# A kernel of attention and decaying traces: whole fp32 projections, and value products in quarters behind the row maxima

## The chip, the cores and the metric

The kernel runs as one program on all 8 cores of one Trainium2 chip; each core takes 2 of the 16 batches. The time is device microseconds (us) of the slowest core. The names used are PE (TensorE, matmul), PEld (its weight loads), DVE (VectorE), ACT (ScalarE), POOL (GpSimd) and SP (SyncE, which here only issues DMAs).

## The reference

Each batch has x (256 tokens x 256 channels, "prev") and a side input x2 of the same shape ("self"). Layer 0 is attention with 16 heads of 16 channels, layer 1 a gated mixture of decaying traces over time. Cut to what matters:

```
query = x2 + b_self;  key = [x + b_prev, x2 + b_self];  value = [x, x2]
q = query @ Wq + bq;  k = key @ Wk + bk;  v = value @ Wv + bv      (16 heads)
score_prev = q . k[prev] / 4, masked beyond the batch's length;  score_self = q . k[self] / 4
weights = softmax([score_prev, score_self]);  x1 = x + (weights @ v) @ Wo + bo
ctx = ema(x1); gated = x1 * sigmoid([x1, ctx] @ Wg + bg); mod = 0.5 + sigmoid(gelu(x1 @ Wn1) @ Wn2)
temporal = sum_d blend_d * ema_d(gated * mod_d)                     (16 traces)
out = x1 + layernorm(gelu(x1 @ Wsoma) * sigmoid(temporal @ Wtemp) @ Wout)
```

## The kernel before

The program is written by hand, engine by engine; every engine runs its instructions in the order in which they stand, and semaphores join them. Eight PSUM banks (two each of `m_bank`, `s_bank`, `o_bank`, `x_bank`) are shared by a list `uses`: a bank's next user waits until the one before it is read.

**Front.** Before the attention, five products per batch are made: q, k (`q_of`, `k_of`), the self key `ks`, the self value `vs` and the value `vp`. Each is `split_product` (L390): weights and inputs are cut into a top part (mask of the high bits, DVE, L898, copied by ACT, L703) and a rest (L903, or POOL, L1282), and rest x top, top x rest and top x top are summed, twelve matmuls of 256 columns in a reduced fp32 form. `WARM` = 7 and `WARM_LATER` = 5 matmuls on a constant tile (L411) stand ahead of them. The biases of `b_self` and `b_prev` come from products of one or two columns (`bias_product`). q and k are then brought to SBUF (L708) and split into three bf16 parts: ACT copies the high part (L714), DVE subtracts (L912), ACT copies the middle part, DVE makes the low part (L917). Six pairs of parts make a contraction of 96 rows, which SP's queue (and POOL's, for k's high part of batch 0) builds in `q_stack` and `k_stack` by 12 DMAs per batch.

**Row of maxima.** For each head one pass of scores (`max_scores`, L446) goes to one of two `m_bank`, and DVE reduces it to the row's maximum (`maximum`, L941). `top_parts` makes three bf16 parts of eight heads' maxima, PE turns them (`top_rows`, L455), ACT copies them (`top_copy`, L739), and SP's queue writes them into `q_stack` as three more rows. Only then can a head's second pass of scores, with the maximum subtracted (`scores`, L466), be made; ACT exponentiates it (`weights`, L753), and PE multiplies four heads at a time with the values (`values`, L479).

**Order on PE.** q0, k0, q1, k1, ks0, vs0, vp0, self scores 0, ks1, vs1; then the 16 maxima of batch 0, with vp1 (after head 3), self scores 1 (after head 5), the turned maxima (after head 11) and elsewhere one constant matmul (`filling`) between them; then for each head maxima of batch 1 and scores of batch 0; then scores of batch 1, with the first batch's output projection and layer 1 begun in between (`between`: sums, blend rows, output bias, attention out, hidden, input gate). After `values(1, 3)` comes the rest of layer 1 of both batches, the tail. Layer 1 and the tail use plain fp32 products (`projected`, L372, and L523): four matmuls of 256 columns, each of which the trace shows as two records.

Of the kernel before, what the change touches and what calls it, by code (L numbers as in the profile page):

```python
# [70 lines left out]
def build(nc, d, out):  # L71
    ctx = ExitStack()
    with ctx:
# [13 lines left out]
        counts = {"pe_max": H, "pe_top": 2, "pe_score": H, "pe_av": 4, "pe_on": 2, "pe_near": CH, "pe_far": 2, "pe_out": 2, "top_t_ready": 2, "probs_ready": H, "o_ready": 2, "max_ready": H, "top_chain": 12, "num_chain": 5, "mod_chain": 3, "near_prod": CH, "states_ready": 2, "norm_chain": 7, "near_added": CH - 1}  # L87
# [4 lines left out]
        def part_of(room, n):  # L92
# [5 lines left out]
        wq_parts, wk_parts, wv_parts = ([sb(f"w{n}_{part}", [P, NB, E], F32R) for part in ("top", "rest")]  # L98
                                        for n in "qkv")
# [11 lines left out]
        bias_q, bias_kp, bias_ks, bias_o = (sb(n, [P, NB]) for n in ("bias_q", "bias_kp", "bias_ks", "bias_o"))  # L111
# [23 lines left out]
        def col(name, n=0):  # L135
# [5 lines left out]
        x_parts, x2_parts = ([[sb(f"{n}_{part}{b}", [P, NB, T], F32R) for part in ("top", "rest")] for b in range(B)]  # L141
                             for n in ("x", "x2"))
# [29 lines left out]
        wq_bits, wk_bits, wv_bits = o_t[:, 0:NB, :], o_t[:, NB:2 * NB, :], temporal  # L172
# [16 lines left out]
        loaded_cols, loaded_wq, loaded_wk, loaded_wv, loaded_ident, loaded_mask, loaded_consts, loaded_rest, stack_consts = (  # L189
            sem(n) for n in ("loaded_cols", "loaded_wq", "loaded_wk", "loaded_wv", "loaded_ident", "loaded_mask", "loaded_consts",  # L190
                             "loaded_rest", "stack_consts"))
        x2_in, x_in, q_stacked, k_stacked, mask_stacked, max_stacked0, max_stacked1, stored = (
            pair(n) for n in ("x2_in", "x_in", "q_stacked", "k_stacked", "mask_stacked", "max_stacked_a",
# [5 lines left out]
        wq_cut, wk_cut, wv_cut, wq_copied, wk_copied, wv_copied, wq_rested, wk_rested, wv_rested = (  # L199
            sem(f"w{n}_{what}") for what in ("cut", "copied", "rested") for n in "qkv")  # L200
# [7 lines left out]
        x2_copied, x_copied = (pair(n) for n in ("x2_copied", "x_copied"))  # L208
        q_high, k_high, q_mid, k_mid = (sig(n) for n in ("q_high", "k_high", "q_mid", "k_mid"))
        q_ready, k_ready, v_ready, v_self_ready, self_score_ready, top_t_ready, self_p_ready, \  # L210
            probs_ready, o_ready, attn_t_ready, hid_ready, soma_ready, gate_g_ready, mod_th_ready, mod_n_th_ready, \
            mod_top_ready, gated_n_ready, gate_t_ready = (sig(n) for n in (
                "q_ready", "k_ready", "v_ready", "v_self_ready", "self_score_ready",
# [3 lines left out]
        x2_cut, x_cut, x2_rested, x_rested = (pair(n) for n in ("x2_cut", "x_cut", "x2_rested", "x_rested"))  # L217
# [16 lines left out]
        uses = [("bias_q", 0, o_bank[0], (set_up, 0, 4)), ("bias_k", 0, o_bank[1], (set_up, 0, DVE_BIAS)), ("q", 0, x_bank[0], (q_ready, 0, 1)),  # L234
                ("k", 0, x_bank[1], (k_ready, 0, 1)), ("ks", 0, s_bank[0], (self_prod_ready, 0, 1)),
                ("vs", 0, s_bank[1], (v_self_ready, 0, 1)), ("vp", 0, o_bank[1], (v_ready, 0, 1)),
                ("self", 0, o_bank[0], (self_score_ready, 0, 1)),
                ("q", 1, m_bank[0], (q_ready, 1, 1)), ("k", 1, m_bank[1], (k_ready, 1, 1))]
        uses += [(f"m{h}", 0, m_bank[h % 2], (max_ready, 0, h + 1)) for h in range(H)]
        uses += [("ks", 1, x_bank[0], (self_prod_ready, 1, 1)), ("vs", 1, x_bank[1], (v_self_ready, 1, 1)),  # L240
                 ("vp", 1, x_bank[0], (v_ready, 1, 1)), ("self", 1, x_bank[1], (self_score_ready, 1, 1)),
                 ("filling", 0, s_bank[1], (v_self_ready, 0, 1)), 
                 ("top0", 0, x_bank[0], (top_t_ready, 0, 1)), ("top1", 0, x_bank[1], (top_t_ready, 0, 2))]
        uses += [(f"a{h}", 0, s_bank[h % 2], (probs_ready, 0, h + 1)) for h in range(H)]
        uses += [(f"m{h}", 1, m_bank[h % 2], (max_ready, 1, h + 1)) for h in range(H)]
        uses += [("av0", 0, o_bank[0], (o_ready, 0, 1)), ("av1", 0, o_bank[1], (o_ready, 0, 2)),
                 ("top0", 1, x_bank[0], (top_t_ready, 1, 1)), ("top1", 1, x_bank[1], (top_t_ready, 1, 2)),
                 ("blend", 0, x_bank[0], (set_up, 0, DVE_NEAR)), ("bias_o", 0, x_bank[1], (set_up, 0, DVE_DONE))]
        uses += [(f"a{h}", 1, s_bank[h % 2], (probs_ready, 1, h + 1)) for h in range(H)]
        uses += [("av0", 1, o_bank[0], (o_ready, 1, 1)), ("av1", 1, o_bank[1], (o_ready, 1, 2))]  # L250
        for b, four in ((0, m_bank + x_bank), (1, s_bank + o_bank)):
# [32 lines left out]

        def over_blocks(row):
            return row[:, :].unsqueeze(1).to_broadcast([P, NB, E])
# [8 lines left out]

        def stack_parts(eng, b, part, stack, ready, done, side, parts=range(NPARTS)):

            for n in parts:
                wait(eng, ready[n], b, 1)
                for at, pairs in enumerate(PARTS):  # L300
                    if pairs[side] == n:
                        eng.dma_start(stack[b][at:MASK_ROW:len(PARTS), :, :], part[b][n]).then_inc(done[b], 16)

        @block.sync
        def _(sp_eng):
# [17 lines left out]
            def same_rows(stack, row, src, done):  # L323

                n = src.shape[0]
                sp_eng.dma_start(stack[row:row + n, :, :], src.unsqueeze(1).to_broadcast([n, H, T])).then_inc(done, 16)

            def other_rows(b):

                same_rows(q_stack[b], MASK_ROW, one_row[:, :], stack_consts)  # L330
                same_rows(k_stack[b], TOP_ROW, minus_rows[:, :], stack_consts)
                same_rows(k_stack[b], MASK_ROW, mask_rows[b:b + 1, :], mask_stacked[b])

            def stack_max(b, e):

                wait(sp_eng, top_t_ready, b, e + 1)
                dst = q_stack[b][TOP_ROW:TOP_ROW + NPARTS, :, :].rearrange("r (h e) t -> r h e t", e=NB)[:, :, e, :]
                sp_eng.dma_start(dst, top_t[b][:, e, :]).then_inc(max_stacked[e][b], 16)

            sp_eng.wait_ge(set_pool, POOL_ROWS)  # L340
            other_rows(0)
            other_rows(1)
            stack_parts(sp_eng, 0, q_part, q_stack, (q_high, q_mid, q_low), q_stacked, 0)
            stack_parts(sp_eng, 0, k_part, k_stack, (k_high, k_mid, k_low), k_stacked, 1, (1, 2))
            stack_parts(sp_eng, 1, q_part, q_stack, (q_high, q_mid, q_low), q_stacked, 0)
            stack_parts(sp_eng, 1, k_part, k_stack, (k_high, k_mid, k_low), k_stacked, 1)
            for name, dst in loads_rest:
                load(dst, name, loaded_rest)
            for b in range(B):
                for e in range(NB):  # L350
                    stack_max(b, e)
# [7 lines left out]
        def _(pe):  # L359
# [110 lines left out]
            def values(b, g):  # L470

                wait(pe, probs_ready, b, 4 * g + 4)
                if g == 0:
                    wait(pe, v_ready, b, 1)
# [148 lines left out]
            for h in range(H):  # L623
# [3 lines left out]
                if h == 4:  # L627
                    top_rows(0, 1)
# [796 lines left out]
```

## Time and profile before

| | |
|---|---|
| median of 2 runs | 125.84 us (125.72 to 125.96) |
| the profiled execution | 125.37 us |
| its longest span, core 3 | 123.6 us |
| spans of the other cores | 121.6 to 122.7 us |
| mean granted clock of TensorE, core 3 | 0.967 |

The span runs from the first to the last instruction on the core; the 1.8 us between it and the execution's own time lie around it. All rows below are of core 3, the slowest. Busy shares are averages over stages with different limits, so the stages are to be read one by one. Times in the rows of a timeline are a start and a length; lengths of matmuls that follow each other overlap, and the distance of their starts is what one costs.

### The profile page before, as it was taken

Reading aid. Unit: us, or ns where it says so; the run is one execution under the profiler, and the core shown is the slowest. Engines: PE = TensorE matmul, PEld = TensorE weight load, DVE = VectorE, ACT = ScalarE, POOL = GpSimd, SP = SyncE. Lnnn points to the kernel's source line nnn. Section 1 sums busy time; section 2 is a strip of 40 time slices with the busy share of each in tenths; the row PEclk is TensorE's granted clock in tenths of the full one; section 3 lists DMA queues with packets and bytes.
Section 4 is the critical chain, followed back from the end, with each engine's and each line's share of the span. In section 5 each row is a group of like instructions: output and inputs, shape, how many; then the busy total and the mean of one; then the engine's idle time right before and its main releaser. Section 6 shows DMA issues by size and latency. Waiting matters only on the chain.

```text
span 123.6 us, 1987 instructions; the slowest of 8 cores (121.6 to 123.6 us)
## 1 busy us (share of the span) xinstructions
PE 106.6 (86%) x701; PEld 76.9 (62%) x701; DVE 82.8 (67%) x186; ACT 52.6 (43%) x106; POOL 40.1 (32%) x57
## 2 busy tenths in 40 slices
PE   5899999996867979996899898797999999899830
PEld 1469999983622435452675465576779988798410
DVE  2389937519799897986685992156997266709671
ACT  4144686692651047784767541637311212020200
POOL 6427406000341003000039920008364828541120
PEclk9999999999995599999999999999999999999997
DMA  3894037877785000000000000000000000000202
GB/s 59 192 325 103 15 92 227 257 213 211 185 290 191 4 5 0 7 0 4 5 4 0 0 5 0 0 0 0 0 0 5 3 3 0 0 0 0 85 0 85
DMA packets 6905, 7.95 MB, mean 64 GB/s; under 512 B 1486, under 2 KB 4880, under 8 KB 6896
## 3 DMA queue, kind: packets, MB, share of 16 engines
q1 hardware_dynamic: 6688, 7.44, 21.1%
q0 software_dynamic: 208, 0.40, 1.2%
q8 instruction: 5, 0.08, 0.3%
q14 instruction: 4, 0.03, 0.1%
HBM read 4.03 MB, written 0.52 MB: 37 GB/s over the span
## 4 chain that ended last, share of the span: by engine, by line
PE 59%; DVE 15%; issue 10%; POOL 5%; DMA 3%; ACT 3%; POOLq 1%; DVEq 0%; SPq 0%; ACTq 0%
PE x_bank L390 8%; PE o_bank L479 7%; PE o_bank L372 6%; DVE row_max L941 6%; PE x_bank L372 6%; PE m_bank L446 5%; PE s_bank L466 5%; POOL qk_room L1325 4%; DMA soma_room<-in_wq 3%; PE m_bank L523 3%; PE m_bank L390 2%; PE s_bank L390 2%; PE o_bank L411 2%; DVE qf L1001 2%; PE m_bank L372 2%
## 5 line engine op out<-in xcount | busy, mean ns | idle before, releaser
L753 ACT ACTIVATE probs<-s_bank 128x512 f32<-128x512 f32 x32 | 18.4, 597 | 16.7 <-PE s_bank L466 16.4
L941 DVE TENSOR_REDUCE row_max<-m_bank 128x2 f32<-128x512 f32 x32 | 21.2, 688 | 6.2 <-PE m_bank L446 6.1
L446 PE MATMUL m_bank<-k_stack,q_stack 97*128 97x256 bf16 x64 | 14.1, 307 | 4.1 <-DVE row_max L941 3.5
L446 PEld LDWEIGHTS m_bank<-k_stack,q_stack 97*128 97x128 bf16 x64 | 4.7, 103 | 12.9 <-DVE row_max L941 10.6
L466 PE MATMUL s_bank<-q_stack,k_stack 100*128 100x256 bf16 x64 | 11.7, 274 | 0.9 <-ACT probs L753 0.7
L479 PE MATMUL o_bank<-probs,v_ones 128*32 128x256 f32 x128 | 8.6, 385 | 1.6 <-ACT probs L753 1.6
L1316 POOL TENSOR_TENSOR state_in<-far_in,mod_n 128x512 f32<-128x512 f32 (+1 forms) x4 | 4.6, 1168 | 12.0 <-DVE mod_n L1015 12.0
L466 PEld LDWEIGHTS s_bank<-q_stack,k_stack 100*128 100x128 bf16 x64 | 5.4, 99 | 4.6 <-ACT probs L753 2.9
L1325 POOL TENSOR_TENSOR qk_room<-qk_room 128x448 f32<-128x448 f32 (+2 forms) x6 | 5.9, 978 | 7.1 <-DVE qk_room L1044 7.0
L411 PE MATMUL o_bank<-warm 128*128 128x512 bf16 x18 | 6.9, 545 | 1.4 <-DVE warm L1104 1.4
L1325 POOL TENSOR_TENSOR qk_room<-qk_room,v_self 128x384 f32<-128x384 f32 (+3 forms) x8 | 5.9, 743 | 2.6 <-DVE v_self L1044 1.4
L479 PEld LDWEIGHTS o_bank<-probs,v_ones 128*32 128x32 f32 x128 | 3.3, 109 | 4.8 <-ACT probs L753 2.8
L411 PE MATMUL s_bank<-warm 128*128 128x512 bf16 x13 | 6.3, 485 | 0.0
L1334 POOL TENSOR_SCALAR soma_room<-blend,pow_col 128x256 f32<-128x256 f32 x2 | 1.1, 554 | 15.7 <-DVE blend L1176 15.7
L1306 POOL TENSOR_TENSOR self_pv<-v_self,self_p 128x512 f32<-128x512 f32 x2 | 2.5, 1242 | 9.4 <-issue 9.4
L1295 POOL TENSOR_TENSOR far_in<-consts,sp 128x768 f32<-128x768 f32 x1 | 1.5, 1491 | 12.0 <-DVE sp L1148 12.0
L411 PEld LDWEIGHTS o_bank<-warm 128*128 128x128 bf16 x18 | 2.2, 134 | 4.3 <-issue 2.2
L1001 DVE TENSOR_TENSOR_SCAN qf<-sp_u,x1t 128x256 f32<-128x256 f32 x4 | 4.7, 1210 | 0.0
L1329 POOL TENSOR_TENSOR rstd<-var_eps,minus_half 128x2 f32<-128x2 f32 x2 | 1.4, 706 | 8.7 <-DVE var_eps L1086 8.7
L1026 DVE SCALAR_TENSOR_TENSOR kf<-qf,x1t 128x512 f32<-128x512 f32 x2 | 1.6, 824 | 3.8 <-ACT qf L800 3.8
L703 ACT ACTIVATE x_top<-x_bits 128x512 fp32r<-128x512 f32 x4 | 2.5, 630 | 3.3 <-DVE x_bits L898 3.3
L975 DVE TENSOR_TENSOR den<-s_bank,self_p 128x16 f32<-128x16 f32 x2 | 0.3, 170 | 4.9 <-PE s_bank L488 4.9
(297 smaller groups left out, 282.0 us busy)
## 6 DMA issues: line engine op xcount, KB each, us to landing
q_stack<-qk_room SPq DMA_DIRECT2D x12, 128.0 KB, 2.9
k_stack<-qk_room SPq DMA_DIRECT2D x9, 128.0 KB, 2.4
x2t<-in_x2t SPq DMA_DIRECT2D x2, 256.0 KB, 5.5
xt<-in_xt SPq DMA_DIRECT2D x2, 256.0 KB, 6.1
wg<-in_wg SPq DMA_DIRECT2D x1, 512.0 KB
out<-result SPq DMA_DIRECT2D x2, 256.0 KB, 2.0
k_stack<-qk_room POOLq DMA_DIRECT2D x3, 128.0 KB, 3.3
soma_room<-in_wq SPq DMA_DIRECT2D x1, 256.0 KB, 3.9
```

Source lines behind the costliest of these rows:

```text
L372: ins = mm(dst, lhs(k), rhs(k), start=(k == (kbs[0] if first is None else first)), stop=(k == (kbs[-1] if last_of is None else last_of)))
L390: last = mm(dst[:, E * n:E * n + E], x[:, k, blk(n)], y[:, k, :], start=(k == 0 and i == 0), stop=(k == NB - 1 and i == 2))
L411: mm(dst[:, :], warm[:, 0:P], warm[:, :], start=True, stop=True)
L446: last = mm(dst[:, T * t:T * t + T], q_stack[b][rows, slot(h), blk(t)], k_stack[b][rows, slot(h), :], start=True, stop=True)
L466: last = mm(dst[:, T * k:T * k + T], k_stack[b][rows, slot(h), blk(k)], q_stack[b][rows, slot(h), :], start=True, stop=True)
L479: last = mm(dst[32 * j:32 * j + 32, T * (g % 2):T * (g % 2) + T], v_ones[b][:, k, h, :], probs[:, h % 8, k, :], start=(k == 0), stop=(k == ...
L523: last = mm(dst[:, T * e:T * e + T], wg[:, k, blk(e)], x1t[b][:, k, :] if k < NB else ctx_t[:, k - NB, :], start=(k == 0), stop=(k == 2 * ...
L753: fn(probs[:, h % 8, :, :], halves(bank_of[f"a{h}", b]), ACT.Exp).then_inc(probs_ready.sem, 1)
L941: v.reduce_max(row_max[b][:, :, h], halves(bank_of[f"m{h}", b]), AX.X).then_inc(max_ready.sem, 1)
L1001: last = v.tensor_tensor_scan(ctx_t[:, c, :], sp_u[:, 0:1].to_broadcast([P, T]), x1t[b][:, c, :], 0.0, ALU.mult, ALU.add)
L1316: last = g.tensor_tensor(state_in[:, lo:hi, :], far_in[:, lo:hi, :], mod_n[:, k, :].unsqueeze(1).to_broadcast([P, hi - lo, D]), ALU.mult)
L1325: g.tensor_tensor(rows, rows, near_p[n % len(near_p)][:, :, 0:CH - n], ALU.add).then_inc(near_added.sem, 1)
```

## The change

1. **Whole fp32 products in place of split ones.** Cuts, rests, their copies, the bias products and `WARM_LATER` go. DVE adds `b_self` and `b_prev` to the inputs (`shifted`), all five products are four fp32 matmuls, `WARM` is 14. q and k of batch 0 come in two banks each, so that a half can be read while the other is made. ACT makes the high part from PSUM, DVE makes the rest from PSUM (`middle`); the full q is written later (`whole_q`), the full k never. The scale of 1/4 moves into the exponentials.
2. **Order.** Ahead of the maxima PE makes only q0, k0, ks0, q1, k1 and self scores 0. The other products are cut into quarters (one contraction block of one output block, a matmul of 256 columns) and stand behind maxima: ks1, vs0, vp0, vs1 behind maxima 0 to 15, vp1 behind 18 to 21. The constant matmuls between maxima go.
3. **One row of 32 maxima.** Scores follow the maxima at a distance of `LAG` = 14; scores 9 to 17 use three banks; a group of values is made in two halves.
4. **Queues.** Constant rows are issued by ACT (batch 0) and POOL (batch 1), mask rows by POOL, the rows of maxima by ACT right after its copy. The loads of layer 1 are split in two. POOL makes the low parts of batch 1 and the last products of the decay tables. Softplus, halved biases and the blend's softmax move ahead of the maxima on DVE and ACT.

```diff
-DVE_BIAS, DVE_EXP, DVE_BLEND, DVE_NEAR, DVE_DONE = 6, 11, 16, 22, 24
+DVE_TAUS, DVE_LOG, DVE_SOFT, DVE_EXP, DVE_BLEND, DVE_NEAR, DVE_DONE = 2, 3, 8, 10, 15, 16, 18
 ACT_EXP = 7
-POOL_VALUES, POOL_ROWS, POOL_FAR = 6, 8, 11
-
-WARM, WARM_LATER = 7, 5
+POOL_VALUES, POOL_ROWS, POOL_FAR, POOL_PREPARED = 6, 8, 11, 14
+
+LAG = 14
+THREE = range(9, 18)
+WARM = 14
...
-            def split_product(name, done, b, lhs, rhs):
-
-                dst = bank(name, b)
-                (lt, lr), (rt, rr) = lhs, rhs
-                for n in range(NB):
-                    for k in range(NB):
-                        for i, (x, y) in enumerate(((lt, rr), (lr, rt), (lt, rt))):
-                            last = mm(dst[:, E * n:E * n + E], x[:, k, blk(n)], y[:, k, :], start=(k == 0 and i == 0),
-                                      stop=(k == NB - 1 and i == 2))
-                last.then_inc(done.sem, 1)
...
+            def part_of_product(name, done, b, lhs, rhs, n, ks):
+
+                dst = bank(name, b) if n == 0 and 0 in ks else bank_of[name, b]
+                last = product(dst[:, E * n:E * n + E], lhs, rhs, ks, 0, NB - 1)
+                if n == NB - 1 and NB - 1 in ks:
+                    last.then_inc(done.sem, 1)
...
+            def by_block(name, done, b, weights, rows, es):
+
+                for e in es:
+                    if b == 0:
+                        bank(f"{name}{e}", b)
+                    elif e == 0:
+                        bank(name, b)
+                    product(block_of(name, b, e), lambda k: weights[:, k, blk(e)], lambda k: rows[:, k, :], range(NB))\
+                        .then_inc(done.sem, 1)
...
+            q_of(0)
+            pe.wait_ge(loaded_wk, 16)
+            k_of(0)
+            ks_of(0)
+            q_of(1)
+            k_of(1)
+            pe.wait_ge(loaded_ident, 48)
+            self_of(0)
+
+            def quarters(first, product_of, b):
+                return {first + NB * n + k: (product_of, b, (n,), (k,)) for n in range(NB) for k in range(NB)}
+
+            pe.wait_ge(loaded_wv, 16)
+            after_max = {**quarters(0, ks_of, 1), **quarters(4, vs_of, 0), **quarters(8, vp_of, 0),
+                         **quarters(12, vs_of, 1), **quarters(18, vp_of, 1)}
+            after_score = {5: [lambda: top_rows(0, 1)], 12: [lambda: top_rows(1, 0)],
+                           20: [lambda: top_rows(1, 1)], 21: [blend_rows], 22: [lambda: sums_natural(0)],
+                           23: [output_bias], 25: [lambda: attended(0)], 27: [lambda: attention_out(0)],
+                           29: [lambda: hidden(0)], 30: [lambda: input_gate(0)]}
+            for n in range(B * H + LAG):
+                if n >= LAG:
+                    s = n - LAG
+                    scores(s // H, s % H)
+                if n < B * H:
+                    max_scores(n // H, n % H)
+                    if n in after_max:
+                        product_of, b, ns, ks = after_max[n]
+                        product_of(b, ns, ks)
+                    if n == 9:
+                        top_rows(0, 0)
+                    if n == 12:
+                        self_of(1)
+                if n >= LAG:
+                    if s >= 5 and s % 4 in (1, 2):
+                        values((s // 4 - 1) // 4, (s // 4 - 1) % 4, s % 4 - 1)
+                    for stage in after_score.get(s, ()):
+                        stage()
+            for k in range(NB):
+                values(1, 3, k)
...
+            def whole_q(b):
+                wait(act, q_res_made, b, NB)
...
+            def high(part, name, made, done, bias, b):
+
+                for e in range(NB):
+                    wait(act, made, b, e + 1 if b == 0 else NB)
+                    fn(part[b][0][:, e, :], block_of(name, b, e), ACT.Identity, bias=bias[:, e:e + 1])\
+                        .then_inc(done.sem, 1)
...
+                wait(act, top_t_ready, b, e + 1)
+                dst = q_stack[b][TOP_ROW:TOP_ROW + NPARTS, :, :].rearrange("r (h e) t -> r h e t", e=NB)[:, :, e, :]
+                act.dma_start(dst, top_t[b][:, e, :]).then_inc(max_stacked[e][b], 16)
...
+            act.wait_ge(set_dve, DVE_SOFT)
+            fn(sp_u[:, 0:1], sp[:, D + 1:D + 2], ACT.Exp, scale=-1.0).then_inc(set_act, 1)
+            act.wait_ge(set_pool, 2)
+            constant_rows(act, 0)
+            high(q_part, "q", pe_q, q_high, bias_q, 0)
+            part_copy(q_part[0][1], q_res, q_res_made, q_mid, 0)
+            high(k_part, "k", pe_k, k_high, bias_k, 0)
+            part_copy(k_part[0][1], k_res, k_res_made, k_mid, 0)
+            whole_q(0)
             act.wait_ge(set_dve, DVE_EXP)
+            fn(blend_t[:, :, :], blend_t[:, :, :], ACT.Exp).then_inc(set_act, 1)
+            act.wait_ge(loaded_consts, 32)
             fn(pow_col[:, :], c_dist, ACT.Exp, scale=neg_sp[:, 0:1]).then_inc(set_act, 1)
             fn(far_out[:, :], c_out_e, ACT.Exp, scale=neg_sp[:, 0:1]).then_inc(set_act, 1)
+            high(q_part, "q", pe_q, q_high, bias_q, 1)
+            self_scores(0)
+            part_copy(q_part[1][1], q_res, q_res_made, q_mid, 1)
+            whole_q(1)
+            high(k_part, "k", pe_k, k_high, bias_k, 1)
+            part_copy(k_part[1][1], k_res, k_res_made, k_mid, 1)
             act.wait_ge(set_pool, POOL_FAR)
             fn(far_in[:, :, :], far_in[:, :, :], ACT.Exp, scale=-1.0).then_inc(set_act, 1)
+            self_values(0)
+            top_copy(0, 0)
+            key_values(0)
             self_scores(1)
             for h in range(H):
                 weights(0, h)
+                if h == 1:
+                    self_values(1)
                 if h == 2:
                     self_weights(0)
+                if h == 5:
                     top_copy(0, 1)
+                if h == 7:
+                    key_values(1)
                 if h == 12:
                     top_copy(1, 0)
+                    sums(0, 0)
             for h in range(H):
                 weights(1, h)
+                if h == 3:
                     sums(0, 1)
+                if h == 4:
                     top_copy(1, 1)
                     self_weights(1)
+                if h == 9:
                     attention_t(0)
+                if h == 12:
                     sums(1, 0)
...
+            def shifted(dst, whole, name, loaded, ready, b):
+
+                dve.wait_ge(loaded[b], 16)
+                for k in range(NB):
+                    last = v.tensor_scalar(dst[b][:, k, :], whole[b][:, k, :], col(name, k), None, ALU.add)
+                last.then_inc(ready[b], 1)
+
...
                     wait(dve, mid, b - 1, 1)
-                v.tensor_tensor(res[ALL], whole[b][ALL], part[b][0], ALU.subtract).then_inc(res_made.sem, 1)
+                for e in range(NB):
+                    wait(dve, high, b, e + 1 if b == 0 else NB)
+                    v.scalar_tensor_tensor(res[:, e, :], block_of(name, b, e), bias[:, e:e + 1], part[b][0][:, e, :],
+                                           ALU.add, ALU.subtract).then_inc(res_made.sem, 1)
...
+            at(DVE_SOFT)
+            shifted(queries, x2t, "b_self", x2_in, queries_ready, 0)
+            shifted(keys, xt, "b_prev", x_in, keys_ready, 0)
+            middle_q(0)
+            middle_k(0)
             lower_q(0)
             lower_k(0)
...
+            blend_maximum()
+            self_products(0)
+            middle_q(1)
+            blend_softmax()
+            for n in range(B * H):
+                maximum(n // H, n % H)
+                if n == 1:
+                    middle_k(1)
+                if n == 5:
                     self_products(1)
+                if n % 8 == 7:
+                    top_parts(n // H, n % H // 8, 0)
+                if n % 8 == 0 and n:
+                    top_parts((n - 1) // H, (n - 1) % H // 8, 1)
+            top_parts(1, 1, 1)
+            blend_rows()
...
+            masked_rows(pool, 0)
+            masked_rows(pool, 1)
             stack_parts(pool, 0, k_part, k_stack, (k_high, k_mid, k_low), [k_high_stacked], 1, (0,))
             step(g.memset(minus_half[:, :], -0.5))
             step(g.memset(hid[HID:HID + 1, :], 1.0))
             pool.wait_ge(loaded_consts, 32)
+            pool.wait_ge(set_dve, DVE_SOFT)
+
+            def lower(part, res, mid, low):
+
+                wait(pool, mid, 1, 1)
+                g.tensor_tensor(part[1][2], res[:, :, :], part[1][1], ALU.subtract).then_inc(low.sem, 1)
+
+            lower(q_part, q_res, q_mid, q_low)
             step(g.tensor_tensor(far_in[:, :, :], c_far_e, sp[:, 0:D].unsqueeze(1).to_broadcast([P, 6 * CH, D]),
                                  ALU.mult))
             assert done[0] == POOL_FAR

+            lower(k_part, k_res, k_mid, k_low)
             pool.wait_ge(set_act, ACT_EXP)
             step(g.tensor_tensor(far_in[:, :, :], far_in[:, :, :], c_far_m, ALU.mult))
+            step(g.tensor_tensor(far_out[:, :], far_out[:, :], c_out_m, ALU.mult))
+            step(g.tensor_scalar(pow_col[:, :], pow_col[:, :], c_slot, None, ALU.mult))
+            assert done[0] == POOL_PREPARED
             def self_values(b):
                 wait(pool, self_p_ready, b, 1)
                 wait(pool, v_self_ready, b, 1)

```

## Rows read from the trace of the kernel before

**Rows 1.** The page: busy us (share of the span) and instructions by engine.

```profile
PE 106.6 (86%) x701; PEld 76.9 (62%) x701; DVE 82.8 (67%) x186; ACT 52.6 (43%) x106; POOL 40.1 (32%) x57
```

**Rows 2.** Stretches: length, busy PE, PEld, DVE, ACT, POOL, clock, DMA share, GB/s.

```profile
26.83:44.26 17.43, 13.93 (x75) 7.04 (x73) 15.21 (x30) 5.47 (x13) 2.99 (x2) 0.80 0.58 168
44.26:56.40 12.14, 11.19 (x108) 5.83 (x109) 9.99 (x27) 8.81 (x18) 1.06 (x1) 1.00 0.01 2
56.40:78.40 22.00, 19.36 (x169) 12.03 (x166) 15.02 (x38) 11.69 (x23) 8.23 (x13) 1.00 0.01 3
78.40:123.60 45.20, 37.34 (x210) 30.71 (x210) 27.25 (x64) 11.47 (x25) 17.72 (x20) 0.98 0.03 12
```

**Rows 3.** The chain of waits, pieces in time order: start, us, what.

```profile
16.03 3.02 PE m_bank L390 x24
...
26.99 0.25 PE m_bank L446 x2
...
34.45 2.49 DVE row_max L941 x4
...
42.82 0.43 PE s_bank L411
...
61.47 0.22 PE s_bank L466 x2
...
66.05 1.00 PE o_bank L479 x16
...
72.94 3.46 PE m_bank L523 x16
```

**Rows 4.** Timeline of PE: start, us, instruction, count, [idle before, its releaser].

```profile
1.45 3.17 PE L411 MATMUL o_bank<-warm 128*128 128x512 bf16 x7 [1.45 <-DVE warm L1104]
...
16.26 0.31 PE L390 MATMUL m_bank<-x_top,wq_top 128*128 128x256 f32 x1
...
35.20 0.39 PE L446 MATMUL m_bank<-k_stack,q_stack 97*128 97x256 bf16 x2 [1.62 <-DVE row_max L941]
...
43.84 0.38 PE L466 MATMUL s_bank<-q_stack,k_stack 100*128 100x256 bf16 x2
```

**Rows 5.** Landings seen by DVE, its subtraction, ACT's copies, the turned maxima, by timeline.

```profile
6.68 0.43 DVE L898 TENSOR_SCALAR x_bits<-x2t 128x512 int32<-128x512 int32 x1 [0.35 <-DMA x2t<-in_x2t]
...
8.45 1.49 DVE L898 TENSOR_SCALAR x_bits<-xt 128x512 int32<-128x512 int32 x1 [0.22 <-DMA xt<-in_xt]
...
16.50 0.69 DVE L917 TENSOR_TENSOR qk_room<-self_pv,qk_room 128x512 bf16<-128x512 f32 x1 [0.69 <-ACT qk_room L714]
...
15.83 0.63 ACT L714 ACTIVATE qk_room<-self_pv 128x512 bf16<-128x512 f32 x1 [1.23 <-DVE self_pv L912]
...
39.72 0.37 ACT L739 ACTIVATE top_t<-x_bank 24x256 bf16<-24x256 bf16 x1 [3.71 <-PE x_bank L455]
...
61.07 1.75 ACT L753 ACTIVATE probs<-s_bank 128x512 f32<-128x512 f32 x3
```

**Rows 6.** Groups by line and shape: count, busy us, mean ns, idle before.

```profile
L430 PE MATMUL x_bank<-head_of,self_prod 128*128 128x8 f32 x8 | 1.0, 246 | 0.0
...
L935 DVE SCALAR_TENSOR_TENSOR self_prod<-x_bank,bias_ks,qf 128x256 f32<-128x256 f32 x2 | 0.9, 476 | 0.0
...
L708 ACT ACTIVATE qf<-x_bank,bias_q 128x256 f32<-128x256 f32 x2 | 0.8, 462 | 0.0
```

**Rows 7.** Stack tiles: duration of an issue in ns, min/median/max, and the landing.

```profile
L302 SPq DMA_DIRECT2D q_stack<-qk_room x12: 581/587/649, 16.0 to 25.7; - x12
...
DMA to landing us min/median/max: 2.3/2.9/4.6
...
L338 SPq DMA_DIRECT2D q_stack<-top_t x4: 698/716/807, 40.1 to 61.1; - x4
```

**Rows 8.** Timelines of DVE and POOL where both read SBUF.

```profile
33.16 1.26 DVE L1151 TENSOR_TENSOR blend_t<-blend_t,blend_m 128x32 f32<-128x32 f32 x1
...
32.88 1.49 POOL L1295 TENSOR_TENSOR far_in<-consts,sp 128x768 f32<-128x768 f32 x1 [12.02 <-DVE sp L1148]
```

More of the change, by code:

```diff
@@ L140, in build @@
         xt, x2t = each("xt", [P, NB, T]), each("x2t", [P, NB, T])
-        x_parts, x2_parts = ([[sb(f"{n}_{part}{b}", [P, NB, T], F32R) for part in ("top", "rest")] for b in range(B)]
-                             for n in ("x", "x2"))
+        keys, queries = each("keys", [P, NB, T]), each("queries", [P, NB, T])
         x_bits, x2_bits = sb("x_bits", [P, NB, T]), sb("x2_bits", [P, NB, T])
@@ L239, in build @@
[L239 to L244, printed above, removed]
@@ L468, in scores, with values @@
                 last.then_inc(pe_score.sem, 1)
[L470 to L474, printed above, removed]
-                dst = bank(f"av{g // 2}", b) if g % 2 == 0 else bank_of[f"av{g // 2}", b]
-                for k in range(NB):
-                    for j in range(4):
-                        h = 4 * g + j
-                        last = mm(dst[32 * j:32 * j + 32, T * (g % 2):T * (g % 2) + T], v_ones[b][:, k, h, :],
-                                  probs[:, h % 8, k, :], start=(k == 0), stop=(k == NB - 1))
-                last.then_inc(pe_av.sem, 1)
+            def values(b, g, k):
+                if k == 0:
+                    wait(pe, probs_ready, b, 4 * g + 4)
+                    if g == 0:
+                        wait(pe, v_ready, b, 1)
+                dst = bank(f"av{g // 2}", b) if g % 2 == 0 and k == 0 else bank_of[f"av{g // 2}", b]
+                for j in range(4):
+                    h = 4 * g + j
+                    last = mm(dst[32 * j:32 * j + 32, T * (g % 2):T * (g % 2) + T], v_ones[b][:, k, h, :],
+                              probs[:, h % 8, k, :], start=(k == 0), stop=(k == NB - 1))
+                if k == NB - 1:
+                    last.then_inc(pe_av.sem, 1)
             def sums_natural(b):
@@ L646, in output_bias @@
                 last.then_inc(set_pe, 1)
-            values(0, 3)
-            between = {1: [lambda: top_rows(1, 1)], 2: [lambda: sums_natural(0)], 3: [blend_rows], 4: [output_bias],
-                       7: [lambda: attended(0)], 9: [lambda: attention_out(0)],
-                       12: [lambda: hidden(0)], 14: [lambda: input_gate(0)]}
-            for h in range(H):
-                scores(1, h)
-                if h >= 5 and h % 4 == 1:
-                    values(1, h // 4 - 1)
-                for stage in between.get(h, ()):
-                    stage()
@@ L658, in _ @@
-            values(1, 3)
+            pe.wait_ge(set_dve, 1)
+            for _ in range(WARM):
+                keep_warm(o_bank[1])
+            pe.wait_ge(loaded_wq, 16)
+            q_of(0)
[8 more added lines that the diff above has]
+                return {first + NB * n + k: (product_of, b, (n,), (k,)) for n in range(NB) for k in range(NB)}
```

354 lines of the change are left out of this document (101 added, 253 removed).

## The prediction

> **What bounds the kernel now.** The busy times come first: PE 86% of the span [rows 1]. That is an average, so the stretches come next, cut where the kind of work changes [rows 2]: a front up to 26.83 us, in which PE makes the products; 17.43 us of batch 0's maxima, DVE busy for 15.21; 12.14 us of batch 1's maxima beside batch 0's scores, PE 11.19; 22.00 us of batch 1's scores and the first batch's layer 1, PE 19.36; a tail of 45.20 us. In the third read (the chain of waits) the reader is to see that the front is PE all through, since the first pass of scores comes right behind the last value product [rows 3], while in the second stretch the chain hangs on the maxima, 0.62 us each. The timeline of PE shows a second thing: a constant matmul of 512 columns costs 0.45 us at the start, and 0.43 at 42.82 [rows 3, 4], the rate of 1.2 GHz; the granted clock of the second stretch is 0.80 [rows 2]. Before 16.26 the rows stand 0.21 us apart, from there on 0.12: the rise to 2.4 GHz, behind matmuls without a gap. It is gone again in the second stretch after PE had stood 1.62 us for a maximum [rows 4].
>
> **The front, part by part.** A fp32 product is 8 records; 16 take 3.46 us [rows 3], so one is 1.73 and a quarter 0.43 at full clock. A split product takes 1.51 (24 records in 3.02). Ten products at 0.22 more are 2.2 us of added PE work; what counts is where they stand.
> - `WARM`: 14 x 0.45 from 1.45 ends at 7.7 [rows 4]. No row shows so long a dense start. The bounds for q0 are 1.7 (full clock) and 3.5 (half); I take 1.8, because it follows six gapless microseconds, against 3.2 before the rise seen.
> - x2 of batch 0 has landed at 6.7, x at 8.4 [rows 5]. The added shifts are two 256-column operations each, about 0.5 us together: queries ready 7.2, keys 9.0. q0 ends at 9.5, k0 at 11.2, ks0 at 13.
> - Split chain: ACT's high halves 0.46, DVE's rests 0.48 each [rows 6], ACT's middle copy 0.63 and DVE's low part 0.69 [rows 5]. In the order of the queues: q high 10, q rest 10.5, q middle 11.1, k high 12.0, k rest 12.5, k middle 13.1, q low 13.2, k low 13.9. DVE's two low parts stand behind both rests, and that sets the date. The last issue (0.59) ends at 14.5 and lands 2.3 to 4.6 later [rows 7]: 17.4 by the median. SP issues nine, POOL three; ACT's and POOL's constant rows end earlier (ACT's two by 8). Softplus, half biases and two ACT table loads are moved ahead; ACT and DVE stand idle there until the loads land, so they cost nothing; if that cover went, each would delay q's high part by its own length.
> - Behind DVE's low parts stand the shifts of batch 1 (ready 14.5), so PE waits 1.5 us, then q1, k1 (3.5) and self scores (0.8) [rows 6]: the first maximum's scores start at 18.8, not 26.83. **Gain 8.0.** PE's order, not the stacks, is late last, by 1.4.
>
> **Maxima 0 to 15.** DVE: 16 x 0.62 [rows 3], rest of k1 (0.95) and a wait of about 0.8 for ACT, which must first copy q1's middle part and write the full q1; self products 0.95 [rows 6]; two stages of `top_parts`, 0.9: 13.5. PE: 16 x 0.25, 16 x 0.43, self scores 0.8, turned maxima 0.25: 11.9, and it waits about 2 us behind k1's rest: 14. I take 14 and end near 33; the old stretch took 17.43, of which some 1.5 was half clock. Removing the constant matmuls costs nothing while quarters of twice their length cover. Scores 0 need the turned maxima of head 9, at about 28.5, plus ACT's copy 0.37, issue 0.7, landing 2.3 or more [rows 5, 7]: 31.9, about where PE comes to them.
>
> **Maxima 16 to 31.** PE: 32 x 0.23, four quarters 1.7, seven half values 3.5 (a group is 1.00 [rows 3]), turned maxima 0.5: 13.1. ACT: 16 x 0.58 [rows 5], three copies 1.7, two top copies with their issue 2.1, self weights 0.2: 13.3. DVE 11.7. No engine covers the other two. The old interleaved stretch took 12.14 for 11.19 busy [rows 2]; the same 8% and one late ACT step make 14.9. End 48.
>
> **The rest to the last values.** PE: 14 scores 3.2, values 4.5, turned maxima 0.25, and the same stages as before, which the chain counts at 8.9 (input gate 3.46): 16.9. Before, 22.00 held 19.36 busy [rows 2]. The waits there are of a chain that stays (sums, normalising, turning, projecting, context), now with fewer scores to hide it; half values and a third bank give some back. With 4 of waits this ends at 69, against 78.4: **9.4 less.** A second way: from the first score the old kernel needs 78.4 - 43.84 = 34.6; add six quarters 2.6 and three more maxima 0.7 to 31.9: 69.8. I take 69.3, so 9.1.
>
> **The tail** keeps its order on every engine and its 45.20. `from_states` waits for POOL's decay tables, done some 60 us earlier; SP's later loads land in the maxima. Nothing.
>
> Sum: 125.37 - 9.1 = **116.3 us**, from the profiled execution, which lies 0.4% under the median 125.84.
>
> **Where rules speak.** DVE's 32-column subtraction took 1.26 us while POOL worked from 32.88 for 1.49, ending with it, though it has 32 columns [rows 8]. The two low parts now on POOL can hold such a DVE step: 0 to 1.3 us each; taken as 0, since DVE's neighbours then are maxima and sums that read PSUM. The Trainium skill ("SBUF — State Buffer", Who interferes with whom) says a DVE instruction with two SBUF inputs and a GpSimd one that reads SBUF exclude each other for their whole length, reductions never; the trace agrees, and by it the blend's softmax could cost 1.3 more, 117.6.
>
> **Rivals.**
> - **The clock falls again (0.15).** PE waits 1.3 to 2 us near 14 and near 21, as long as the 1.62 ahead of the old fall; the quarters behind speak against it. The old fall held 7 us. Half pace for 7 us in the maxima costs PE 3.5 to 5: 120.5. The Trainium skill ("TensorE: Matmul & The Clock Gate", HAM oscillation) says a waiting PE is throttled and starts each burst cold; a late first rise would be the same case.
> - **The row hands waits on (0.12, no change).** PE's three in-order neighbours wait for each other at each head. At the old 1.02 us per score (32.6 for 32) for all 32 + 14 steps less overlap, the last values fall at 18.8 + 14 x 1.0 + 32 x 1.3 = 74 to 77: 121 to 124. For it: no engine has slack in maxima 16 to 31. Against: the old stretch lost 8% only.
> - **Slower: half pace through the whole row (0.05).** The place is 18.8 to 48, the price 1 us per us of PE work, 25 in all, beyond a slack of about 4. The gain is gone after 13 us of such work, and it is 2% slower after 16; all 25 give 137, a middle case 130. Against: fp32 rows of layer 1 hold 3.46 at full clock.
> - **The stacks are not ready earlier (0.04).** If landings queue behind input loads, the first maximum stays near 26: 124.
> - **More (0.06).** The last stretch's waits vanish: 111.5 to 112.
>
> **Numbers.** The forecast has 0.58, its own range 112.5 to 119.5: both ends of the clock at q0, the landing (2.3 to 4.6), POOL's 0 to 2.6, waits of 1 to 7 in the last stretch. With the first rival the range is **112 to 122.5**; outside are most of the second, the slower case and the late stacks. No change means within 2%, 123.3 to 128.4, which is what a measurement can tell. Faster 0.79, same 0.16, slower 0.05.
>
> **What would show it.** First scores of maxima at 18 to 20 with the stack landed before; PE rows at 2.4 GHz from q0; 0.67 us or so per maximum with a quarter between; first score at 31 to 33; last maximum near 48; last values at 67 to 71; the tail 45. Wrong would be: matmuls at 0.43 us per 512 columns inside the row, a stack wait ahead of the first maximum, idle DVE and PE together among maxima 16 to 31, or a tail that grew.

## The result: slower, 133.12 us, with most cores at a granted clock of 0.81

The changed kernel took 133.12 us (132.55 to 133.69) against 125.84 us before: a ratio of 1.062, with an interval of 1.058 to 1.067. The forecast was 116.3 us, and its range of 112 to 122.5 does not hold the result. The profiled execution took 132.55 us.

The first view to read of any program on eight cores is the table of cores. Here it is for that execution: the span of each core, and the mean clock granted to its TensorE.

```profile
core 0: 128.2 us, clock 0.827
core 1: 130.1 us, clock 0.820
core 2: 130.7 us, clock 0.811
core 3: 130.5 us, clock 0.818
core 4: 116.4 us, clock 0.985
core 5: 115.7 us, clock 0.997
core 6: 129.2 us, clock 0.819
core 7: 129.7 us, clock 0.823
```

Two cores ran the same instructions in 116.4 and 115.7 us, six needed 128 to 131 us. All three executions of this kernel had such slow cores: 6, 4 and 8 of the 8, at mean clocks from 0.803 to 0.827 and spans from 128.2 to 131.9 us. The six others in them stand between 115.3 and 117.4 us. Nothing like it is in the kernel before: 19 executions, timed beside the experiments, have every core between 0.93 and 0.99. Since the metric is the slowest core, the kernel is as slow as its slowest pair. This can't be dropped as disturbance, because no execution was free of it; so the text below reads the two kinds of core apart, and takes the time from the slow ones.

The fall is sharp. These are four stretches of core 3 and three of core 5 of the same execution (columns as in rows 2: length, busy times of PE, PEld, DVE, ACT and POOL, granted clock, DMA share, GB/s). First core 3:

```profile
10.00:12.00 2.00, 2.00 (x10) 1.75 (x9) 1.03 (x3) 1.42 (x4) 0.40 (x1) 0.93 1.01 164
21.79:56.60 34.81, 33.21 (x211) 19.91 (x212) 25.79 (x54) 15.59 (x30) 5.42 (x6) 0.78 0.31 83
56.60:78.90 22.30, 21.41 (x152) 12.41 (x152) 11.06 (x28) 9.75 (x19) 8.06 (x13) 0.81 0.00 1
78.90:130.50 51.60, 44.25 (x210) 35.94 (x210) 27.27 (x64) 11.47 (x25) 17.36 (x20) 0.81 0.03 11
```

and core 5, cut at the same work (row of maxima, batch 1's remaining scores, tail):

```profile
21.02:51.70 30.68, 27.59 (x211) 16.64 (x212) 25.17 (x54) 15.32 (x30) 5.48 (x6) 1.00 0.38 98
51.70:70.90 19.20, 18.15 (x152) 10.85 (x150) 11.84 (x28) 9.75 (x19) 8.06 (x13) 1.00 0.01 1
70.90:115.70 44.80, 37.17 (x210) 30.72 (x210) 27.33 (x64) 11.47 (x25) 17.55 (x20) 0.99 0.04 13
```

On core 3 the clock begins to fall inside the stretch of 10 to 12 us and reads 0.81 from then to the last work, apart from some microseconds at 0.50. Two rows of its PE say what work stood there:

```profile
10.44 2.10 PE L369 MATMUL o_bank<-queries,mixed 128*128 128x256 f32 x8
...
21.79 0.42 PE L451 MATMUL m_bank<-k_stack,q_stack 97*128 97x256 bf16 x2 [2.41 <-DMA k_stack<-qk_room]
```

The fall comes near 11.3 us, inside the first self key and behind 4.3 us of gapless fp32 products. The other fallen cores follow by 13.1 us, while the first scores of any maximum on any core stand at 20.37. Whatever brings the fall in this execution stands ahead of the row of maxima.

The counts of instructions agree between the cores, and ACT, DVE and POOL are busy for nearly the same time; only PE's busy time grows: 5.62 us in the row, 3.26 in the middle, 7.08 in the tail. The spans of the stretches grow by 4.13, 3.10 and 6.80. The tail is the plainest case: 210 matmul records on both cores, 37.17 us of PE work at 0.99 and 44.25 at 0.81, and 6.80 us of it reaches the end. The change did nothing to the tail's order; it lost there through the clock alone.

### What the change itself did, on a core that kept its clock

The timeline of PE on core 5 (start, length, instruction, idle before) answers rows 4:

```profile
1.45 5.29 PE L399 MATMUL o_bank<-warm 128*128 128x512 bf16 x14 [1.45 <-DVE warm L1096]
6.92 1.97 PE L369 MATMUL x_bank<-queries,soma_room 128*128 128x256 f32 x8 [0.17 <-DVE queries L889]
...
21.02 0.38 PE L451 MATMUL m_bank<-k_stack,q_stack 97*128 97x256 bf16 x2 [2.34 <-DMA k_stack<-qk_room]
21.24 0.60 PE L369 MATMUL o_bank<-queries,mixed 128*128 128x256 f32 x2
21.67 0.38 PE L451 MATMUL m_bank<-k_stack,q_stack 97*128 97x256 bf16 x2
...
33.20 0.38 PE L471 MATMUL s_bank<-q_stack,k_stack 100*128 100x256 bf16 x2
...
69.78 1.07 PE L484 MATMUL o_bank<-probs,v_ones 128*32 128x256 f32 x16 [0.69 <-ACT probs L740]
```

The reader is to see four dates. q0 runs at full clock from 6.92 (8 records in about 1.8 us); the first maximum's scores stand at 21.02, where the front before ended at 26.83 [rows 2]; a maximum and its quarter cost 0.65 us (21.02 to 21.67), with no wait between; the first scores stand at 33.20 instead of 43.84 [rows 4], and the last values end at 70.9 instead of 78.4 [rows 2]. With a tail of 44.8 that makes 115.7. Had all cores been like the six undisturbed ones (up to 117.4), the time with the 1.8 us around the span would have been 118 to 119, inside the range on record.

The stretch ahead of the first maximum is the one where the plan was late. The chain of waits of core 4 (start, us, what):

```profile
14.26 0.61 SPq L317
14.87 0.04 issue
14.92 5.50 DMA k_stack<-qk_room
20.41 0.20 issue
20.61 0.46 PE m_bank L451 x2
```

The last part of k was issued at 14.92, and landed 5.50 us later; rows 7 have a median of 2.9 and a longest of 4.6. PE stood 1.88 us on this core, 2.34 on core 5 and 2.41 on core 3 for it. Behind this wait the clock of core 4 read 0.50 from about 20.8 to 24.2 us, and its first maximum and quarter took 1.1 us in place of 0.65; on core 5, behind a longer wait, it stayed at 1.00. Core 4 still ended only 0.7 us behind core 5.

### The profile page after: what moved, and what is told of

Its sections match the earlier page's. It is cut to its first block, busy times and chain, and to the rows that moved or that the text cites. A ratio compares the mean times of both kernels' runs of the same rounds, so it can differ in the third digit from the quotient of the medians.

```text
span 130.7 us, 1830 instructions; the slowest of 8 cores (115.7 to 130.7 us)
## 1 busy us (share of the span) xinstructions
PE 117.2 (90%) x634; PEld 80.7 (62%) x634; DVE 74.9 (57%) x178; ACT 48.7 (37%) x99; POOL 41.7 (32%) x63
## 4 chain that ended last, share of the span: by engine, by line
PE 72%; DVE 7%; issue 7%; DMA 4%; SPq 3%; ACT 3%; POOLq 1%; POOL 1%; DVEq 0%; ACTq 0%
PE x_bank L369 11%; PE o_bank L484 8%; PE o_bank L369 7%; PE m_bank L451 6%; PE s_bank L471 6%; PE o_bank L399 5%; DMA q_stack<-qk_room 4%; PE m_bank L369 4%; PE m_bank L529 3%; PE o_bank L529 3%; SPq L317 3%; DVE row_max L930 3%; PE s_bank L369 3%; PE s_bank L571 2%; PE m_bank L571 2%
## 5 line engine op out<-in xcount | busy, mean ns | idle before, releaser
L740 ACT ACTIVATE probs<-s_bank 128x512 f32<-128x512 f32 x29 | 16.9, 596 | 14.9 <-PE s_bank L471 14.1
L484 PE MATMUL o_bank<-probs,v_ones 128*32 128x256 f32 x128 | 11.6, 444 | 0.7 <-ACT probs L740 0.7
L451 PEld LDWEIGHTS m_bank<-k_stack,q_stack 97*128 97x128 bf16 x64 | 6.5, 111 | 6.3 <-issue 3.1
L399 PE MATMUL o_bank<-warm 128*128 128x512 bf16 x20 | 7.7, 563 | 1.4 <-DVE warm L1096 1.4
L484 PEld LDWEIGHTS o_bank<-probs,v_ones 128*32 128x32 f32 x128 | 2.7, 113 | 5.1 <-issue 3.6
L369 PE MATMUL o_bank<-queries,mixed 128*128 128x256 f32 x16 | 5.8, 485 | 0.0
L369 PE MATMUL x_bank<-gate_room,x2t 128*128 128x256 f32 x16 | 5.6, 438 | 0.0
L369 PE MATMUL s_bank<-keys,mixed 128*128 128x256 f32 x16 | 4.2, 412 | 0.0
L369 PEld LDWEIGHTS o_bank<-queries,mixed 128*128 128x128 f32 x16 | 3.7, 256 | 0.5
```

The source lines that it names most:

```text
L369: ins = mm(dst, lhs(k), rhs(k), start=(k == (kbs[0] if first is None else first)), stop=(k == (kbs[-1] if last_of is None else last_of)))
L399: mm(dst[:, :], warm[:, 0:P], warm[:, :], start=True, stop=True)
L451: last = mm(dst[:, T * t:T * t + T], q_stack[b][rows, slot(h), blk(t)], k_stack[b][rows, slot(h), :], start=True, stop=True)
L484: last = mm(dst[32 * j:32 * j + 32, T * (g % 2):T * (g % 2) + T], v_ones[b][:, k, h, :], probs[:, h % 8, k, :], start=(k == 0), stop=(k == ...
L740: fn(probs[:, h % 8, :, :], halves(bank_of[f"a{h}", b]), ACT.Exp, scale=SCALE).then_inc(probs_ready.sem, 1)
```

## The experiments

Theories: **A**, whole fp32 products at full clock bring the clock of 0.81; **B**, a dense start at full clock beside the input loads brings it; **C**, the dense row of maxima and quarters brings it. C was put although the profile of the changed kernel speaks against it: its cores fell 7 to 9 us ahead of the row. All four kernels ran on one chip and share the 19 executions of the kernel before, median 126.01 us. The changed kernel itself was not run again beside them; that this chip too shows the fall is known from the first experiment.

### Without the constant matmuls ahead

```diff
-WARM = 14
+WARM = 0
```

> The changed kernel without its 14 constant matmuls, so that the front's products begin at half clock. Theory A (the fp32 products at full clock, without gaps, bring the clock of 0.81): the front still reaches full clock, some 4 us later, and most cores still fall to 0.81, time 130 to 135 us. Theory B (a dense start at full clock beside the input loads brings it): the cores stay near 0.97 and the time is 117 to 121 us. Theory C (the dense row of maxima and quarters brings it): the front at full clock, the fall to 0.81 only behind 22 us, 130 to 134 us.

Measured: 132.49 us median (131.40 to 132.92, 6 executions). In each of the six some cores fell (6, 4, 2, 6, 4 and 2 of them, spans 128.7 to 131.1 us); the others took 115.6 to 118.2 us. The table of the profiled one:

```profile
core 2: 116.6 us, clock 0.993
core 3: 115.8 us, clock 0.988
core 4: 130.3 us, clock 0.830
core 5: 130.7 us, clock 0.831
```

and three stretches of its core 5, which date the fall:

```profile
13.60:20.30 6.70, 5.43 (x25) 4.46 (x25) 4.78 (x14) 3.33 (x9) 2.32 (x5) 1.00 0.89 239
20.00:22.00 2.00, 2.00 (x16) 1.74 (x15) 1.83 (x8) 0.65 (x3) 0.00 (x0) 0.94 0.86 182
22.00:24.00 2.00, 2.00 (x12) 1.53 (x11) 1.46 (x3) 1.53 (x5) 1.76 (x2) 0.81 0.63 145
```

and one of its core 6:

```profile
20.00:21.00 1.00, 0.31 (x3) 0.22 (x2) 0.63 (x3) 0.65 (x3) 0.00 (x0) 0.85 1.10 191
```

The time is what theory A asked for, and B's 117 to 121 us is out: the fall does not need the early full clock beside the loads. It moved from 11 to 13 us to 20 to 22 us (core 6 fell near 20.2, core 7 near 20.5, cores 4 and 5 near 21.1 and 21.3), where the second group of fp32 products ends and the row begins. The first scores of a maximum on any core stand at 20.40, and core 6 made its own at 21.29, so here too the first fall came ahead of the row, if only by 0.2 us. Of the three theories as they were put, A is left; yet the first group of fp32 products, which reached full clock at 10.5 to 14 us on all cores, brought no fall. A side result: on undisturbed cores the 14 constant matmuls gained nothing that the spans show (115.6 to 118.2 us without them, 115.3 to 117.4 with them).

### The kernel before, with whole fp32 products in its own order

```diff
-                (lt, lr), (rt, rr) = lhs, rhs
+                whole = {id(wq_parts): wq, id(wk_parts): wk, id(wv_parts): wv, id(x_parts[0]): xt[0],
+                         id(x_parts[1]): xt[1], id(x2_parts[0]): x2t[0], id(x2_parts[1]): x2t[1]}
+                x, y = whole[id(lhs)], whole[id(rhs)]
...
-                        for i, (x, y) in enumerate(((lt, rr), (lr, rt), (lt, rt))):
-                            last = mm(dst[:, E * n:E * n + E], x[:, k, blk(n)], y[:, k, :], start=(k == 0 and i == 0),
-                                      stop=(k == NB - 1 and i == 2))
+                        last = mm(dst[:, E * n:E * n + E], x[:, k, blk(n)], y[:, k, :], start=(k == 0),
+                                  stop=(k == NB - 1))
```

> The kernel before with its order and its waits, but each of the ten split products made as one whole fp32 product of the raw weights and inputs (the cuts and copies are still made, and not used). Work added: 10 x 0.22 us on TensorE. Theory A: the granted clock falls to 0.81 on most cores within some microseconds of the first fp32 product at full clock, 138 to 145 us. Theories B and C: the clock stays near 0.97 and the time is 127 to 129 us.

Measured: 127.46 us median (126.43 to 129.95, 10 executions); the ratio to the kernel before, which leaves out the four longest (128.71 to 129.95), is 1.006, interval 1.001 to 1.011. The lowest mean clock of a core in all ten is 0.934. Theory A, as it was put, fell. The stretches of core 1 show how much fp32 work ran at full clock:

```profile
14.00:18.00 4.00, 4.00 (x20) 3.55 (x20) 2.43 (x5) 2.74 (x6) 1.27 (x1) 1.00 0.17 33
18.00:22.00 4.00, 4.00 (x20) 3.52 (x19) 2.15 (x4) 2.61 (x5) 2.12 (x5) 1.00 0.77 218
22.00:26.00 4.00, 4.00 (x24) 3.64 (x23) 2.09 (x4) 2.47 (x5) 0.00 (x0) 1.00 0.94 225
26.00:28.80 2.80, 2.80 (x14) 2.38 (x14) 0.00 (x0) 2.71 (x6) 0.00 (x0) 1.00 0.58 162
```

That is 14.8 us of PE without a gap, nearly all of it whole fp32 products of the same weights and inputs (without the added biases), half of the time beside transfers of over 200 GB/s, and the clock column reads 1.00 throughout. The column alone is no proof, as it reads 1.00 ahead of its first change even where the rows stand at half pace (the kernel before up to 16.26 us), and the means of the tables count such a front as full clock; here the products confirm it, each starting 1.7 to 1.8 us behind the one before, where a product at half pace takes 3.4. All eight cores had PE busy without a gap and a clock of 1.00 at once from 14 to 24 us, and on core 6 the first fp32 product ran at full clock from 7.64 us on, beside the input loads. In the changed kernel the first cores fell 4.3 us into such work. The products themselves cost little, as forecast: the ten, at 0.22 us more each, were 2.2 us of work and come to 0.7 us in the ratio (1.4 between the medians); the part that is missing was not traced further.

### The kernel before, at full clock from the start

```diff
-WARM, WARM_LATER = 7, 5
+WARM, WARM_LATER = 14, 5
```

> The kernel before with 14 constant matmuls ahead in place of 7, so that its split products start at full clock near 8 to 10 us, beside the input loads. Theory B: the clock falls to 0.81 on most cores, 135 to 142 us. Theories A and C: clock near 0.97 to 0.99, 122 to 126 us, since the front's products run at full clock earlier.

Measured: 126.03 us median (125.65 to 126.97, 10 executions), ratio 1.001 (0.998 to 1.004), no core below 0.933. PE on core 3:

```profile
1.45 5.60 PE L411 MATMUL o_bank<-warm 128*128 128x512 bf16 x14 [1.45 <-DVE warm L1104]
6.88 0.95 PE L372 MATMUL o_bank<-cols,soma_room 128*128 128x1 f32 x8
7.69 1.24 PE L411 MATMUL o_bank<-warm 128*128 128x512 bf16 x5
8.62 0.44 PE L390 MATMUL x_bank<-x_rest,wq_top 128*128 128x256 f32 x1
8.89 0.28 PE L390 MATMUL x_bank<-x_top,wq_rest 128*128 128x256 f32 x1
9.01 0.28 PE L390 MATMUL x_bank<-x_top,wq_top 128*128 128x256 f32 x1
```

The records of the split product stand 0.12 us apart from 8.89 on, where they stood 0.21 apart until 16.26 before [rows 4]: the front does run at full clock from its start. It brings neither the fall nor a gain: the first maximum's scores stand at 27.02 on this core against 26.83 [rows 2], as PE then waits in other places. Some cores show 0.50 near 24 us now, behind such a wait. Theory B is out for split products.

### The changed kernel with constant products in the front

q and k of both batches and the self key of batch 0 are not computed here; bf16 matmuls on a tile of ones stand in their place, sixteen of 256 columns for each product, which take as long (1.74 us against 1.73 at full clock), and the stacks, the maxima and the scores then work on constants too.

```diff
-                    product(block_of(name, b, e), lambda k: weights[:, k, blk(e)], lambda k: rows[:, k, :], range(NB))\
-                        .then_inc(done.sem, 1)
+                    for i in range(8):
+                        last = mm(block_of(name, b, e), warm[:, 0:P], warm[:, 0:T], start=(i == 0), stop=(i == 7))
+                    last.then_inc(done.sem, 1)
...
+                for e in range(NB):
+                    for i in range(8):
+                        last = mm(dst[:, E * e:E * e + E], warm[:, 0:P], warm[:, 0:T], start=(i == 0), stop=(i == 7))
```

> The changed kernel with q0, k0, ks0, q1 and k1 replaced by constant bf16 matmuls of the same count of columns (q, k and the self key of the first batch are then not computed). TensorE is as busy as before the edit. Theory A: without fp32 data in the front the clock holds past 20 us; it falls later, if at all, 117 to 125 us. Theory B: it still falls to 0.81 near 12 us, 130 to 134 us. Theory C: it falls behind 22 us, 128 to 133 us.

Measured: 120.86 us median (120.66 to 120.96, 4 executions), ratio 0.959 (0.957 to 0.962). No core of the four executions is below 0.960. The profiled one, its slowest core and its fastest:

```profile
core 4: 115.4 us, clock 0.997
...
core 6: 119.1 us, clock 0.962
```

and two stretches of core 6:

```profile
22.00:26.00 4.00, 3.93 (x13) 2.65 (x14) 2.73 (x5) 0.53 (x1) 1.02 (x1) 0.50 1.02 255
...
90.00:100.00 10.00, 9.94 (x63) 9.05 (x62) 5.67 (x12) 2.27 (x5) 6.54 (x8) 1.00 0.01 2
```

Two things follow. With TensorE as busy as in the changed kernel, and with the fp32 quarters of real data still in the row, the clock of 0.81 is gone in all four executions: neither the order of instructions nor the share of busy time is enough for it, what the front computes with matters. And with the clock held, a kernel of the change's order takes 5 us less than the kernel before on the whole chip, with 118.8 to 119.1 us on the slowest core of its executions; it leaves work out, so this is no time of the change itself. Two things stand between core 6 and the 115.4 of core 4: its row begins 1.4 us later (22.07 against 20.69), and it then runs at 0.50 until about 28 us, where core 4 keeps 1.00 behind a wait of 2.06 us.

This run does not say whether the format (fp32 against bf16), the values in the front, or the values in the row of maxima, which also became constant, is what counts.

## Why the prediction was wrong, point by point

- **The front.** Forecast 18.8 for the first maximum's scores, found 20.6 and 21.0 on the two undisturbed cores, 21.8 on core 3. The clock at q0 was chosen rightly. The constant matmuls ended at 6.74 on core 5 and not at 7.7, as the clock rose among them, but PE then waited for the inputs to be shifted. ACT's and DVE's queues ran within about 1 us of the dates given (last part of k issued at 14.92, forecast 13.9). The term that was mis-sized is the landing: 2.9 us taken from rows 7, bound 4.6, found 5.50 on the critical issue and a median of 4.7 to 4.8 for the k stack. "PE's order, not the stacks, is late last" was therefore false: PE waited 1.88 to 2.41 us for the stacks. PE's own work was ready at 18.7, as forecast. In the 5.5 us of that landing SP issued five loads of layer 1 and the first parts of batch 1 as well (the loads at 15.6 to 18.4, where the kernel before has them behind 30 us); that they made it slower is likely, but no run moved them.
- **Maxima 0 to 15 and the first scores.** Forecast 31.9 for the first scores, found 33.20 on core 5: the loss at the start, less 0.9 made up in the stretch. The maximum with its quarter cost 0.65 us for 0.67 forecast.
- **Maxima 16 to 31.** End forecast 48, found 51.7. The row of 32 took 30.7 us for 29.2. Its start lay 2.2 later and its length 1.5 beyond the sum.
- **To the last values.** 19.2 us for the 21 forecast. PE was busy for 18.15 where 16.9 was summed, and waited 1.05 us where 4 were taken: two errors of opposite sign. That half values and more distance gave back the waits is a reading, not tested. The end at 70.9 to 71.5 lies 1.6 to 2.2 beyond 69.3.
- **The tail.** 44.8 and 44.9 for 45.2, on cores that kept their clock. On core 3 it took 51.6.
- **POOL and DVE.** The blend's softmax (18.0 to 19.1 on core 4) ended before POOL's first low part (19.66); its product of two SBUF inputs over 32 columns took 0.19 us with POOL idle, where rows 8 have 1.26 for such an operation beside POOL. The maximum beside POOL's second low part (24.66) kept its 0.69 us. The added 1.3 did not come.
- **The step that failed is the clock.** The sum was made at full clock throughout, with half clock as the only other case: rivals one and "slower" both knew 0.50 alone. Rival one did come, on cores 2, 3, 4 and 6, for 3 to 4 us each where 7 had been priced; core 4, which met nothing else, began its row 0.4 us ahead of core 5 and ended 0.7 us behind it, some 1.1 us against the 3.5 to 5 given to the rival. What decided the time was 0.81, on pairs of cores, from 11 to 13 us to the end. The slower rival named the right resource and even its size (130 to 137 us), but its mechanism, half pace through the row from 18.8, was not this one: the fall began in the front, went to a third level, and never ended, so that nearly half of the loss (6.80 of 14.8 us between cores 3 and 5) lies in the tail, where the prediction wrote "nothing". It had been given 0.05, against 0.79 for faster. Three of the four signs of being wrong that the prediction named did appear: a stack wait ahead of the first maximum, half pace inside the row on some cores, and a tail that grew.

No row of the kernel before could have shown the level, since none of its cores falls to it. What could have been read there is that eight cores ran with PE 86% busy [rows 1] at a clock near full behind the front, and that nothing in the trace says whether other work in the front would keep it. More busy time alone is not the reason: the fourth experiment is as busy and does not fall. The Trainium skill has the level, in "TensorE: Matmul & The Clock Gate", Part 1: a peak-current limit takes a die to 13/16 of full clock once three of its cores run dense matmuls, and it depends on the data. The numbers bear out the level (0.81) and the hold while the load lasts (to the end of the kernel), and the fourth experiment is in line with a dependence on what is multiplied, though it changed the format too. They differ in who falls: in the profiled execution cores 6 and 7 fell and cores 4 and 5 of the same die did not, and in the first experiment as few as two cores of eight fell; and the kernel before ran dense on all eight without it. The measurement decides, and by it the rule is a risk, not a certainty.

**What stays open.** Which part of the changed front brings the fall. Fp32 products of the same operands, dense and at full clock for 14.8 us, don't (second experiment); an early full clock, from before 7 us on, with split products doesn't (third); the changed order with constants in place of q, k and the first self key doesn't (fourth); and without the early full clock the changed kernel still falls, only some 9 us later (first). Left are combinations, and none that is simple covers both kernels that fall. A row of fp32 quarters and real scores behind the front is not needed, as the first cores fell ahead of it in both. A pause and a restart between two groups of fp32 products stand ahead of the fall in the first experiment, but not in the changed kernel, where core 3 had no pause. Input loads beside fp32 products at full clock stand ahead of the fall in the changed kernel, but not in the first experiment, where the first product ran at half pace; and one core of the second experiment had them without a fall. The work of the other engines beside the front was not varied at all. The changed kernel with its pauses filled or with a later start, with real values in bf16 in the front or ones in fp32, and the kernel before with both fp32 products and the early full clock on all cores, would tell more. They were not run, and no cause among them is claimed. A version that beats both kernels with all its work done was not run either; the fourth experiment leaves work out and is none.

## What to carry to other kernels

When a change alters what TensorE computes with, or in which order, on all cores, a sum of durations from the old trace is a sum at the old clock: give the case of a lower granted clock its own price, which is the whole of PE's work behind the fall (here 14 us of 116), tail included. Read the table of cores before any other view; if some cores of one execution are 14 us faster on the same instructions, explain the clock first and the order of work second. And do not size the landing of a DMA by the median of the old queue when other transfers move into the same microseconds: here it was 2.9 us before and 5.50 where it counted.

## What the runs showed of the hardware that was not expected

- TensorE was granted 0.81 of full clock on two, four, six or all eight cores in each of 9 executions of the changed kernel with and without its constant matmuls, while in 39 executions of the kernel before and its two variants, and in 4 with constant operands in the front, no core has a mean below 0.931. Fallen cores took 128.2 to 131.9 us, the others 115.3 to 118.2.
- In all nine of these executions neighbouring cores go together: 0 and 1, 2 and 3, 4 and 5, 6 and 7 fall as a pair or hold as a pair, within one die. In the two profiled ones the cores of a pair fell within some 0.3 us of each other.
- Once fallen, a core stayed at 0.81 over a wait of 2.41 us of its PE and, after a spell at 0.50, came back to 0.81 and not to full clock.
- The tail's PE work of 37.17 us at 0.99 took 44.25 us at 0.81: a factor of 1.19, a little less than the 1.22 of the clocks.
- Transfers of 128 KB within SBUF took 5.0 us (to `q_stack`) and 4.5 us (to `k_stack`, from SP) to land by the median on core 4, where the kernel before has 2.9 and 2.4 on core 3.
